# Expert gating kept in PSUM, the output bias added by a matmul, and the output scaled by VectorE

### Which function is being tuned?

```python
h1 = _lora_in(xf, W1, b1, A1, B1)            # [tokens, expert, 512]
h3 = _lora_in(xf, W3, b3, A3, B3)
g = jax.nn.silu(h1) * h3
y_e = _lora_out(g, W2, b2, A2, B2)           # g @ W2.T + low-rank part + b2
y = jnp.einsum('te,ted->td', gates, y_e)
...
x = x + gb * y
```

### Which lines change?

The gated values are written back into the first half of their PSUM bank, over h1, and `g_full` goes. The output bias is put into `yb` by a matmul of ones with two rows, its high part on partition 0 and its low part on partition 32 (33 partitions, the others zero), at the start of each output tile. GpSimd makes these rows at the head of its stream, before it loads the tile counts into registers; SyncE loads the bias ahead of the first weights, on two partitions in place of 128. VectorE multiplies `yb` by `scale` straight into `y_sb`; `y_mid` and GpSimd's multiply go. VectorE waits for `goal_set` before that, and one wait of TensorE, on `h_read` ahead of each hidden block, goes.

```diff
--- before.py
+++ after.py
@@ -1086,19 +1086,19 @@
 
         low_parts = [sb(f"low_parts{i}", [LOWROWS, LOWCOLS], F32R) for i in range(2)]
         b13 = sb("b13", [P, 2, E, HK])
-        b2_rows = sb("b2_rows", [P, E, C])
+        b2_rows = sb("b2_rows", [33, E, C])
+        b2_parts = sb("b2_parts", [33, E, C], F32R)
+        ones_r = sb("ones_r2", [33, P], F32R)
         tile_x = sb("tile_x", [P, 2, C])
         tile_m = sb("tile_m", [P, 2, META])
         x_hi = sb("x_hi", [P, KC, FT], F32R)
         x_lo = sb("x_lo", [P, KC, FT], F32R)
         silu = sb("silu", [P, HK, FT])
-        g_full = sb("g_full", [P, HK, FT])
         g_hi = sb("g_hi", [P, HK, FT], F32R)
         g_lo = sb("g_lo", [P, HK, FT], F32R)
         scale = sb("scale", [P, 2, C])
         goal_f = sb("goal_f", [P, 2, 1])
         goal = sb("goal", [P, 2], I32)
-        y_mid = sb("y_mid", [P, 2, C])
         y_sb = sb("y_sb", [P, 2, C])
         cnt = sb("cnt", [P, E], I32)
         cnt_up = sb("cnt_up", [P, E], I32)
@@ -1118,7 +1118,8 @@
         rows_in, turned, x_hi_done, x_split = (sem(n) for n in ("rows_in", "turned", "x_hi_done", "x_split"))
         h_ready, silu_ready, h_read, g_hi_done, g_split, y_ready, y_read, y_kept = (
             sem(n) for n in ("h_ready", "silu_ready", "h_read", "g_hi_done", "g_split", "y_ready", "y_read", "y_kept"))
-        meta_in, meta_taken, goal_set, y_scaled = (sem(n) for n in ("meta_in", "meta_taken", "goal_set", "y_scaled"))
+        meta_in, meta_taken, goal_set, b2_in, b2_step = (
+            sem(n) for n in ("meta_in", "meta_taken", "goal_set", "b2_in", "b2_step"))
 
         def tile_counts(eng):
 
@@ -1145,6 +1146,9 @@
                     sp.dma_start(low_parts[e % 2][row * R:(row + 1) * R, :].bitcast(F32), low_d[row, e * R:(e + 1) * R, :]
                                  ).then_inc(low_in[e % 2], 16)
 
+            for row in (0, 32):
+                sp.dma_start(b2_rows[row:row + 1, :, :], b2.rearrange("e c -> (e c)").partition_broadcast(1).rearrange("p (e c) -> p e c", e=E)
+                             ).then_inc(b2_in, 16)
             load_low(0)
             for j in range(6):
                 load_weights(0, j)
@@ -1175,8 +1179,6 @@
             load_rows(0, 0)
             load_low(1)
             sp.dma_start(b13[:], b13_all).then_inc(biases_in, 16)
-            sp.dma_start(b2_rows[:], b2.rearrange("e c -> (e c)").partition_broadcast(P).rearrange("p (e c) -> p e c", e=E)
-                         ).then_inc(biases_in, 16)
             for j in range(6):
                 load_weights(1, j)
             for e in range(E):
@@ -1252,8 +1254,6 @@
                 hi, lo = w_hi[e % 2], w_lo[e % 2]
                 pe.wait_ge(x_split, g + 1)
                 for m in range(HK):
-
-                    pe.wait_ge(h_read, 4 * g + (m + 1))
                     for which in range(2):
                         parts = [(kc, w, xs) for kc in range(KC) for w, xs in ((hi, x_hi), (hi, x_lo), (lo, x_hi))]
                         for q, (kc, w, xs) in enumerate(parts):
@@ -1266,13 +1266,15 @@
                 turn()
 
                 pe.wait_ge(y_read, g + 1)
+                for u in range(2):
+                    pe.matmul(yb[u][:, 0:C], ones_r[:], b2_parts[:, e, :], start=True, stop=False)
                 for m in range(HK):
                     pe.wait_ge(g_split, 4 * g + (m + 1))
                     for u in range(2):
                         for q, (gs, w) in enumerate(((g_hi, hi), (g_lo, hi), (g_hi, lo))):
                             mm = pe.matmul(yb[u][:, 0:C], gs[:, m, u * P:(u + 1) * P],
                                            w[:, 4 + m // 2, (m % 2) * C:(m % 2 + 1) * C],
-                                           start=(m == 0 and q == 0), stop=(m == HK - 1 and q == 2))
+                                           start=False, stop=(m == HK - 1 and q == 2))
                     if m == HK - 1:
                         mm.then_inc(y_ready, 1)
 
@@ -1284,6 +1286,7 @@
                 fold(0, j)
             pe.wait_ge(rows_in, 16)
             turn()
+            pe.wait_ge(b2_step, 5)
             for e in range(E):
                 pe.wait_ge(split_done, e + 1)
                 for part in range(2):
@@ -1308,7 +1311,7 @@
             def take_meta(e, g):
 
                 act.wait_ge(meta_in, 16 * g + 16)
-                act.wait_ge(y_scaled, g + 1)
+                act.wait_ge(y_read, g + 1)
                 act.nop(nofuse=True)
                 for u in range(2):
                     nc.scalar.activation(scale[:, u, :], tile_m[:, u, 1 + E:META], ACT.Copy, scale=tile_m[:, u, 1 + e:2 + e])
@@ -1330,7 +1333,7 @@
                         if m == 1:
                             act.wait_ge(y_ready, g + 1)
                         act.wait_ge(h_read, 4 * g + (m + 4))
-                        nc.scalar.copy(g_hi[:, m - 1, :], g_full[:, m - 1, :]).then_inc(g_hi_done, 1)
+                        nc.scalar.copy(g_hi[:, m - 1, :], h_bank[m - 1][:, 0:FT]).then_inc(g_hi_done, 1)
                         if m - 1 < len(splits):
                             split_high(e + 1, splits[m - 1])
                         if m == 2:
@@ -1339,7 +1342,7 @@
             for j in range(6):
                 split_high(0, j)
             take_high(0)
-            act.wait_ge(biases_in, 32)
+            act.wait_ge(biases_in, 16)
             for e in range(E):
                 for part in range(2):
                     tile(e, base[e] + part, fold_range(part) if e + 1 < E else ())
@@ -1382,20 +1385,22 @@
                 for m in range(HK + 1):
                     if m < HK:
                         dve.wait_ge(silu_ready, 4 * g + (m + 1))
-                        v.scalar_tensor_tensor(out=g_full[:, m, :], in0=h_bank[m][:, FT:2 * FT], scalar=b13[:, 1, e, m:m + 1],
+                        v.scalar_tensor_tensor(out=h_bank[m][:, 0:FT], in0=h_bank[m][:, FT:2 * FT], scalar=b13[:, 1, e, m:m + 1],
                                                in1=silu[:, m, :], op0=ALU.add, op1=ALU.mult).then_inc(h_read, 1)
                     if m:
                         dve.wait_ge(g_hi_done, 4 * g + m)
-                        v.tensor_tensor(g_lo[:, m - 1, :], g_full[:, m - 1, :], g_hi[:, m - 1, :].bitcast(F32), ALU.subtract
+                        v.tensor_tensor(g_lo[:, m - 1, :], h_bank[m - 1][:, 0:FT], g_hi[:, m - 1, :].bitcast(F32), ALU.subtract
                                         ).then_inc(g_split, 1)
                     if m < len(merges):
                         merge(e + 1, merges[m])
                 take_low(g + 1)
                 dve.wait_ge(y_ready, g + 2)
-
-                dve.wait_ge(y_scaled, g + 1)
+                dve.wait_ge(meta_taken, g + 2)
+
+                dve.wait_ge(goal_set, g + 2)
+                dve.nop(nofuse=True)
                 for u in range(2):
-                    ins = v.tensor_tensor(y_mid[:, u, :], yb[u][:, 0:C], b2_rows[:, e, :], ALU.add)
+                    ins = v.tensor_tensor(y_sb[:, u, :], yb[u][:, 0:C], scale[:, u, :], ALU.mult)
                 ins.then_inc(y_read, 1)
 
             for j in range(6):
@@ -1415,6 +1420,18 @@
         @block.gpsimd
         def _(pool):
             g = nc.gpsimd
+            g.memset(b2_parts[:].bitcast(F32), 0.0).then_inc(b2_step, 1)
+            pool.wait_ge(b2_step, 1)
+            g.tensor_copy(ones_r[:], k.ones[0:33, :]).then_inc(b2_step, 1)
+            pool.wait_ge(b2_in, 32)
+            pool.wait_ge(b2_step, 2)
+            g.tensor_copy(b2_parts[0:1, :, :], b2_rows[0:1, :, :]).then_inc(b2_step, 1)
+            pool.wait_ge(b2_step, 3)
+            g.tensor_copy(b2_parts[32:33, :, :], b2_rows[32:33, :, :]).then_inc(b2_step, 1)
+            pool.wait_ge(b2_step, 4)
+            g.tensor_tensor(b2_parts[32:33, :, :], b2_rows[32:33, :, :], b2_parts[32:33, :, :].bitcast(F32), ALU.subtract
+                            ).then_inc(b2_step, 1)
+            pool.sem_inc(meta_taken, 1)
             n, base = tile_counts(pool)
 
             def split_low(e, j):
@@ -1435,18 +1452,13 @@
                 pool.nop(nofuse=True)
                 g.tensor_copy(goal[:], goal_f[:].rearrange("p u a -> p (u a)")).then_inc(goal_set, 1)
                 pool.wait_ge(y_read, t + 2)
-                pool.nop(nofuse=True)
-                g.tensor_tensor(y_sb[:], y_mid[:], scale[:], ALU.mult).then_inc(y_scaled, 1)
                 pool.wait_ge(goal_set, t + 2)
-                pool.wait_ge(y_scaled, t + 2)
                 pool.nop(nofuse=True)
                 for u in range(2):
                     g.indirect_dma_start(out, bass.IndirectOffsetOnAxis(ap=goal[:, u:u + 1].bitcast(U32), axis=0),
                                          y_sb[:, u, :], None, compute_op=ALU.add).then_inc(y_kept, 16)
 
-            pool.sem_inc(y_scaled, 1)
             pool.sem_inc(goal_set, 1)
-            pool.sem_inc(meta_taken, 1)
             for e in range(E):
                 for part in range(2):
```

### What does the profiler show before the change?

One profiled execution on the slowest core, in us unless ns is written; L12 is line 12 of the kernel. 1 busy time (PEld: TensorE's weight loads), 2 busy tenths in 40 slices (PEclk: granted clock), 3 DMA queues, 4 the chain that ended last, 5 costly groups with the idle time before them and its releaser, 6 DMA issues. The chain is left out here.

```text
span 1122.2 us, 22616 instructions
## 1 busy us (share of the span) xinstructions
PE 932.2 (83%) x6666; PEld 737.0 (66%) x6666; DVE 683.9 (61%) x2108; ACT 606.9 (54%) x1413; POOL 409.9 (37%) x407
## 2 busy tenths in 40 slices
PE   6596997998989988989989732289999898998995
PEld 3263665665756756657657522269889797897995
DVE  3685775776776757758777521355666656666553
ACT  2285774775775757757767500144444445454442
POOL 1043313322225124232221402045555656556544
PEclk9798998998998989999999965599999999999998
DMA  7688745946566468467654131776575556744443
GB/s 223 125 184 212 182 110 124 210 96 173 124 131 170 114 125 194 120 168 150 125 171 97 64 83 76 223 223 138 145 182 113 156 126 152 208 76 126 85 87 47
DMA packets 98049, 158.14 MB, mean 141 GB/s; under 512 B 12916, under 2 KB 58741, under 8 KB 97070
## 3 DMA queue, kind: packets, MB, share of 16 engines
q1 hardware_dynamic: 80862, 124.13, 44.9%
q0 software_dynamic: 17104, 33.10, 13.0%
HBM read 104.23 MB, written 65.76 MB: 151 GB/s over the span
## 5 line engine op out<-in xcount | busy, mean ns | idle before, releaser
L637 ACT ACTIVATE probs<-s_bank,neg_max 128x512 f32<-128x512 f32 (+3 forms) x512 | 254.6, 539 | 109.2 <-DVE neg_max L908 108.1
L908 DVE CUSTOM_DVE_ANT_0 s_bank<-s_bank,bias_w 128x512 f32<-128x512 f32 (+3 forms) x512 | 240.7, 510 | 46.6 <-PE s_bank L472 34.6
L493 PE MATMUL t_bank<-ident,probs 128*128 128x128 f32 x1280 | 213.3, 283 | 16.1 <-DVE probs_t L917 8.6
L472 PE MATMUL s_bank<-k_st,q_st 128*128 128x512 f32 (+3 forms) x512 | 175.4, 386 | 50.6 <-DMA k_st<-qk_d 25.0
L493 PEld LDWEIGHTS t_bank<-ident,probs 128*128 128x128 f32 x1280 | 148.5, 145 | 50.4 <-issue 16.0
L1260 PE MATMUL h_bank<-x_hi,w_hi 128*128 128x256 f32 x560 | 163.1, 291 | 1.4 <-issue 1.4
L1324 ACT ACTIVATE silu<-h_bank,b 128x256 f32<-128x256 f32 x140 | 66.2, 473 | 176.4 <-PE h_bank L1260 176.3
L1260 PE MATMUL h_bank<-x_lo,w_hi 128*128 128x256 f32 x560 | 159.6, 285 | 0.0
L1260 PE MATMUL h_bank<-x_hi,w_lo 128*128 128x256 f32 x560 | 159.4, 285 | 0.0
L646 ACT COPY probs_t<-t_bank 128x512 f32<-128x512 f32 (+1 forms) x256 | 123.6, 483 | 64.1 <-PE t_bank L493 64.0
L472 PEld LDWEIGHTS s_bank<-k_st,q_st 128*128 128x128 f32 x512 | 90.3, 197 | 96.8 <-ACT probs L637 52.8
(11 more groups left out here) (185 smaller groups left out, 1560.3 us busy)
## 6 DMA issues: line engine op xcount, KB each, us to landing
q_st<-qk_d SPq DMA_DIRECT2D x128, 128.0 KB, 4.6
k_st<-qk_d SPq DMA_DIRECT2D x128, 128.0 KB, 4.4
rows_d<-pad_d SPq DMA_DIRECT2D x24, 521.0 KB, 5.9
raw<-in_w_all SPq DMA_DIRECT2D x48, 256.0 KB, 3.9
tile_m<-rows_d SPq DMA_DIRECT2D x35, 265.0 KB, 4.0
tile_x<-rows_d SPq DMA_DIRECT2D x36, 256.0 KB, 3.6
qk_d<-part_hi SPq DMA_DIRECT2D x32, 256.0 KB, 5.6
qk_d<-part_lo SPq DMA_DIRECT2D x32, 256.0 KB, 5.8
```

Source lines behind the costliest of these rows:

```text
L472: mm = pe.matmul(s_bank[n % 4][:, col:col + w], q_st[m][:, hl, j * P:(j + 1) * P], k_st[m][:, hl // 2, 0:w], start=True, stop=True)
L493: mm = pe.transpose(t_bank[n % 2][:, col:col + P], probs[h % 4][:, src:src + P], k.ident[:])
L637: nc.scalar.activation(probs[i % 4][:, P_AT[j]:P_AT[j] + w], s_bank[(3 * i + slot) % 4][:, col:col + w], ACT.Exp, bias=neg_max[:, i % 4, j ...
L908: v.tensor_tensor_reduce(s, s, k.bias_w[:, i, T - w:T], -1.0, BIG, ALU.add, ALU.min, neg_max[:, i % 4, j:j + 1]).then_inc(biased, 1)
```

### How long did it take before?

| | |
|---|---|
| runs | 1124.75, 1129.81, 1138.96 us (median 1129.81) |
| profiled execution: time, span | 1123.93 us, 1122.2 us |
| busy over the span: PE, DVE, ACT, POOL | 932.2, 683.9, 606.9, 409.9 us |
| granted TensorE clock, mean | 0.932 of full speed |
| `g_lo` on DVE, 140 instructions of 128x256 | 97.3 us, mean 695 ns |
| `y_sb` on POOL, 35 instructions | 44.8 us, mean 1280 ns |
| first expert matmul on `h_bank` | 726.24 us |

### What happened to the run time?

New time over old: 0.9869, so faster.

The kernel after takes 1118.47 us (median of 6 runs, 1113.39 to 1121.44), against 1132.17 us before (median of 6, 1124.75 to 1138.96): a ratio of 0.9869, 95% interval 0.9822 to 0.9915. The profiled execution took 1113.39 us (1123.93 before), with a span of 1111.6 us.

A forecast was written before the change was run, and what follows sets the result against it. TensorE was taken as nearly always busy while the experts run (210.0 of 225 us). Terms -18 - 2 - 1.5 + 9.4 + 1 = -11 us, from 1125 to 1130, gave 1114 to 1119; predicted 1116 us, range 1104 to 1128.

The forecast's parts named there:

- The stall of g_lo: TensorE's output matmuls wait 21.8 us for g_lo; with gated values in PSUM some 18 us of it go.
- What held g_lo up: VectorE's g_lo subtraction, 695 ns against y_mid's 419, read as held up by GpSimd while all operands are in SBUF.
- That PSUM is what cures it: With the gated values in PSUM, VectorE's g_lo should cost about 0.42 us, saving some 18 us.
- The bias matmuls: Two added for each of 35 tiles on TensorE, at 0.134 us each: 70 cost 9.4 us, nearly all on its path.
- The end: GpSimd's multiply (1.28 us) leaves the path from last eviction to last scatter: 1.5 us saved with its hand-over.
- The weights' wait at the fold: One fold waits 3.3 us for a merge awaiting weights; without the full-width bias copy sharing the DMA, perhaps 2 us go.
- The bias rows in time: GpSimd's preparation of the bias rows should end before the first tile.
- the 1 us for their loads: Two small loads ahead of the weights were to add about 1 us.
- The road to slower: VectorE's output multiply waits for GpSimd's goal: 0.7 us in each of 35 tiles (24 us), about 1145 us; over 2% slower 0.05.

### Why the total was right, and two of its terms were not

The forecast was 1116 us, 11 us faster; it came out 13.7 us faster by the medians (1132.17 to 1118.47), and 10.6 us by the two traces' spans. The main cause of the measured outcome: VectorE's g_lo subtractions stop being held up by GpSimd's w_lo splits, which takes 27 us off the expert stage, and some 17 us of that is paid back by the two bias matmuls of each tile, most of it because they have 33 rows among matmuls of 128. Where a figure below is said to be from the fourth tile on, it is from the start of the fourth tile to the end of the last output matmul, read from the traces; there the granted clock is 1.00 in each (but for 3.4 us at 0.50 in the kernel before), while in the first three tiles it differs from trace to trace (0.81 in the kernel after).

- **The stall of g_lo: right in kind, sized at 18 us, in truth 27.** With the gated values in PSUM and nothing else changed, the kernel took 1099.14 us against 1128.02, and the stage from the first expert matmul to the last output matmul 355.4 us against 382.3 (from the fourth tile on 315.7 against 342.1). The forecast took 18 of the 21.8 us that TensorE's matmuls had waited for g_lo. TensorE's idle time in the stage was 25.1 us; and it was busy for 357.2 us before and for 352.9 us with the stall gone, with the same 2716 matmuls. So the 21.8 us were not all that the stall cost here.
- **What held g_lo up: shown.** The forecast read it as GpSimd holding up VectorE while all operands are in SBUF. All 27 subtractions over 0.5 us overlapped a w_lo split. When the split was replaced by a write of zeros, which leaves out the low part of the weights, g_lo fell from 695 to 421 ns with its operands still in SBUF, the 13 that overlapped such a write took 416 to 418 ns, and the kernel took 1100.68 us against 1125.31. The Trainium skill, page "SBUF — State Buffer", section "Who interferes with whom", says that a VectorE instruction with two SBUF inputs contends with a GpSimd instruction that reads SBUF and not with one that only writes it, and that one with at most one SBUF input, outside the two-port modes, doesn't contend; the traces agree (those 13 were not held up, and no g_lo with an operand in PSUM was over 0.43 us).
- **That PSUM is what cures it: only half true.** The forecast put the whole gain down to the move into PSUM. With that move undone and the rest of the change kept, the kernel took 1117.83 us, about the same as the whole change (1118.47; from the fourth tile on 333.1 against 331.8 us). So the rest of the change holds a second cure, and the traces point to GpSimd's multiply going to VectorE. In a tile that prepares weights the first w_hi is ready about 4.7 us after the start of the output's eviction in the kernel before, and no later in the one with the gated values in SBUF and no bias matmuls; but GpSimd starts its second scatter issue 4.8 to 5.6 us after it in 13 such tiles before, with the multiply (1.28 us) ahead of it, and 3.4 to 3.5 us in the same 13 tiles without. Without it GpSimd comes to the first split before the second is ready, and the splits no longer run as a pair of 3.1 us. With the gated values in SBUF and no bias matmuls the kernel took 1098.58 us and formed no pairs, so it wasn't the slower tile that gave GpSimd the time. The multiply moved to VectorE by itself, on the kernel before, was not tried, so this second cause is argued from the traces and not shown. The two parts of the change cure the same stall, and their gains don't add: beside the bias matmuls the move into PSUM gave 1.3 us on top of the rest, without them 5.7 us (320.2 against 314.5 us from the fourth tile on).
- **The bias matmuls: sized at 9.4 us, in truth some 17.** This is the step that failed most. Taking them out, which leaves out the output bias, made the kernel 21.0 us faster than the whole change by the medians (1097.44 us), which were not timed together, 14.6 us by the ratios to the kernel before (0.974 against 0.9869), and 17.3 us in the traces from the fourth tile on (314.5 against 331.8). The forecast gave each the mean of TensorE's other matmuls, 0.134 us, and so supposed that loads and matmuls of 33 rows follow those of 128 rows without a gap. With the same matmuls padded with zero rows to 128 the kernel took 1102.58 us, and 319.6 us from the fourth tile on: 12.2 of the 17.3 us are the 33 rows (9 us by the ratios, 15.9 by the medians), 5.1 the work. In a tile without weight preparation the period was 9.01 us before, 9.28 with 128 rows and 9.67 with 33; in one with weight preparation it was 11.17 us without bias matmuls, 11.18 with 128 rows and 11.53 with 33. For the bias matmuls no number of rows but 33 and 128 was tried. The Trainium skill, page "TensorEngine Tiling (Array Packing)", section "Key Properties", states that a change of the tiling mode drains the TensorE; the gaps on both sides of the bias matmuls (0.53 us from the start of the four transposes before them to their own start with 33 rows, 0.36 with 128; then 0.43 and 0.32 to the first output matmul) would fit that, but no run here shows whether 33 rows make another mode or what the engine does in them. The Trainium skill, page "TensorE: Matmul & The Clock Gate", section "LDWEIGHTS (loading the stationary operand)", says that a weight load's time depends on its columns and not on its rows; the trace agrees for the load alone (medians of 186 ns with 33 rows, 191 ns with 128), and shows that this is not the price.
- **The end: sized at 1.5 us, in truth 1.9 to 2.7** (13.6 us from the last output matmul to the end before, 10.9 after). Beside the multiply the kernel before lost 0.75 us there: its last eviction ended at 1109.43 us, and GpSimd set the goal, which comes first in its order, only at 1110.18. In the kernel with the gated values in PSUM and nothing else changed, where the multiply stays and the goal came before the eviction's end, it took 12.8 us.
- **The weights' wait at the fold, 2 us by the forecast: not borne out as the change's.** The 3.3 us were gone after, but they had shrunk to 0.7 us as well in the kernel with the gated values in PSUM alone, which keeps the wide bias load.
- **The bias rows in time: right; the 1 us for their loads: not to be told from the noise.** GpSimd ends the rows at 716.99 us, the first expert matmul is at 729.56. The two small loads put 0.55 us ahead of the others, within what the start varies by: from the matmul that counts the rows to the first expert matmul it took 23.3 us after, and 23.2 us with the gated values in PSUM alone, where no line of that piece had changed, against 21.75 before.
- **The road to slower, VectorE waiting for the goal: not taken.** It waited once, 1.7 us.

So the total came out right by luck: two terms were too small by 8 to 9 us each, one on either side.

### What carries over to other kernels?

A VectorE instruction that takes several times its usual length is to be laid beside what GpSimd does at that moment: one operand in PSUM, or GpSimd's reads moved in time, may each cure it, and the second is then worth less than it would be alone. A small matmul put among large ones is to be priced by the gap that it opens in the stream, on both sides of it, and not by the mean of its neighbours; padding its rows with zeros to those of its neighbours is worth a try, and here would have given back 12 of the 17 us. When a change has several parts, a run of each part alone tells what their sum hides: here the three edited lines of the gated values alone were worth 29 us, twice the whole change. And before two traces are compared over a stretch, the granted clock in it is to be compared first: here it was 0.81 in the first three tiles of one trace and 0.96 in those of another.

### What had not been expected of the hardware

In a tile without weight preparation, two matmuls of 33 rows between matmuls of 128 rows cost 0.66 us of the period (9.01 to 9.67 us), the same two with 128 rows 0.27 us. And a g_lo that meets two w_lo splits of GpSimd back to back waits for both: 2.86 us beside a pair of 3.12 us, 0.82 us beside a single one of 1.28 us, 0.41 us alone and 0.42 us beside a GpSimd memset.
